# A selective-scan layer: the step size by one Softplus activation with a table of its own, in place of four activations and a VectorE combination

**Profiler page.** The page is one execution under the profiler, slowest core; times in us unless marked ns, Lnnn a source line. Parts: engine busy times, 40 slices in busy tenths (PEclk is TensorE's granted clock), DMA queues, the critical chain, the costliest instruction groups (busy, mean ns, idle before and its releaser), DMA issues.

```text
span 2414.1 us, 19744 instructions
## 1 busy us (share of the span) xinstructions
PE 2274.9 (94%) x5404; PEld 974.2 (40%) x5404; DVE 2098.3 (87%) x2547; ACT 1295.6 (54%) x2306; POOL 2002.3 (83%) x869
## 2 busy tenths in 40 slices
PE   7999999999998999999999999999997699999999
PEld 4553344444443344333333344443333233333344
DVE  4424799999997999999999999999999999999971
ACT  4645466566655555665556555665556444444520
POOL 0003789999997999999999999999999999999960
PEclk9999999999999999999999999999999799998999
DMA  4436233222326633333336633333224522222234
GB/s 156 148 124 252 70 105 110 79 97 95 110 87 203 254 104 119 125 121 109 108 115 233 231 107 115 127 119 113 99 85 168 192 74 66 66 66 68 81 125 157
DMA packets 142845, 300.80 MB, mean 125 GB/s; under 512 B 22352, under 2 KB 45136, under 8 KB 138640
## 3 DMA queue, kind: packets, MB, share of 16 engines
q1 hardware_dynamic: 142736, 299.54, 36.7%
HBM read 227.92 MB, written 71.43 MB: 124 GB/s over the span
## 4 chain that ended last, share of the span: by engine, by line
PE 41%; DVE 24%; POOL 16%; issue 9%; ACT 7%; DMA 1%; SPq 0%; DVEq 0%; ACTq 0%; POOLq 0%
PE ps L574 18%; POOL hb L1338 10%; DVE hb L1193 8%; DVE da L1193 7%; PE ps L666 6%; PE ps L649 6%; POOL hb L1350 5%; DVE ps L1222 4%; ACT da L952 3%; PE ps L707 3%; DVE hb L1210 2%; PE da L574 2%; PE ps L539 1%; PE ps L601 1%; PE da L707 1%
## 5 line engine op out<-in xcount | busy, mean ns | idle before, releaser
L1338 POOL TENSOR_TENSOR hb<-dtu,bb 128x1024 f32<-128x1024 f32 x512 | 1193.5, 2358 | 40.0 <-DVE dtu L1178 39.7
L952 ACT ACTIVATE da<-ndt,aex 128x512 f32<-128x512 f32 x1024 | 682.0, 685 | 858.8 <-DVE hb L1210 603.3
L1350 POOL TENSOR_TENSOR hb<-hb,cb 128x1024 f32<-128x1024 f32 x352 | 828.9, 2358 | 113.5 <-ACT states L959 83.5
L666 PE MATMUL ps<-hb,idt 128*128 128x512 f32 x1024 | 489.4, 616 | 51.2 <-DVE hb L1210 26.1
L1193 DVE TENSOR_TENSOR_SCAN hb<-da,hb 128x512 f32<-128x512 f32 x384 | 454.6, 1210 | 39.5 <-ACT da L952 35.9
L1193 DVE TENSOR_TENSOR_SCAN hb<-da,states,hb 128x512 f32<-128x512 f32 x320 | 392.5, 1267 | 15.1 <-ACT da L952 14.0
L707 PE MATMUL ps<-yb,wo 128*128 128x512 f32 x858 | 390.6, 607 | 14.7 <-DVE xo L1247 14.7
L1222 DVE TENSOR_TENSOR ps<-ps,hb 128x512 f32<-128x512 f32 x512 | 347.8, 679 | 40.2 <-PE ps L666 31.6
L574 PE MATMUL ps<-xn,wx 128*128 128x512 f32 x768 | 345.6, 604 | 3.9 <-issue 3.9
L574 PE MATMUL ps<-xn,wg 128*128 128x512 f32 x768 | 342.5, 596 | 4.4 <-ACT fo L887 4.4
L666 PEld LDWEIGHTS ps<-hb,idt 128*128 128x128 f32 x1024 | 192.7, 194 | 323.8 <-issue 213.0
(11 more groups left out here) (137 smaller groups left out, 1745.6 us busy)
## 6 DMA issues: line engine op xcount, KB each, us to landing
wx<-w_in SPq DMA_DIRECT2D x64, 512.0 KB, 3.7
wo<-w_o SPq DMA_DIRECT2D x58, 512.0 KB, 3.5
wg<-w_g SPq DMA_DIRECT2D x48, 512.0 KB, 3.6
u_d<-uo SPq DMA_DIRECT2D x64, 256.0 KB, 2.0
ui<-u_d SPq DMA_DIRECT2D x64, 256.0 KB, 3.2
bb<-bc_d SPq DMA_DIRECT2D x16, 1024.0 KB, 8.3
cb<-bc_d SPq DMA_DIRECT2D x16, 1024.0 KB, 6.7
sgi<-sg_d SPq DMA_DIRECT2D x64, 256.0 KB, 3.6
```

What stands on the lines that cost most here:

```text
L666: ins = mm(p_y, idt[:], hb[:, q, n, :], start=(q == 0 and n == 0), stop=(q == PE_U[c] - 1 and n == U - 1))
L952: f(da[:, n, :], ndt[:, gs % 2, :], ACT.Exp, scale=aex[:, gs % 2, k:k + 1]).then_inc(act_da, 1)
L1338: nc.gpsimd.tensor_tensor(hb[:, q], w, bb[:, q * U:(q + 1) * U, :], ALU.mult).then_inc(pool_b, 1)
L1350: nc.gpsimd.tensor_tensor(hb[:, q], hb[:, q], cb[:, q * U:(q + 1) * U, :], ALU.mult).then_inc(pool_c, 1)
```

**Timings so far.**

| what | value |
|---|---|
| median of 3 runs | 2411.3 us (2410.2 to 2412.83) |
| the profiled execution | 2416.36 us, span 2414.1 us |
| granted TensorE clock, mean | 0.974 of full speed |
| busy PE / DVE / ACT / POOL | 2274.9 / 2098.3 / 1295.6 / 2002.3 us |
| same, 800 to 1300 us | 483.3 / 488.6 / 292.7 / 483.4 of 500 us |
| same, 1900 to 2350 us | 420.6 / 422.1 / 204.4 / 423.1 of 450 us |
| chain that ended last | PE 41%, DVE 24%, POOL 16%, issue 9%, ACT 7% |
| largest wait of ACT | L952 for DVE L1210, 603.3 us in 159 waits |

**Task.**

```python
dt = softplus(ts @ W_dt.T + b_dt)            # (token, channel)
A = -exp(A_log)                              # (channel, state)
def step(state, inp):
    dt_t, B_t, C_t, u_t = inp
    dA = exp(dt_t[..., None] * A)
    state = state * dA + (dt_t * u_t)[..., None] * B_t[:, None, :]
    y = einsum('bdn,bn->bd', state, C_t)
    return (state, y)
...
y = (ys + x * D) * silu(gate)
return y @ W_out.T                           # then joined with a feed-forward branch
```

**Change tried.** Softplus is one activation of the matmul's result, written back over it, with its own table loaded ahead of it. The result is now positive; the sign goes into the 16 rates, which ScalarE negates with a small Copy. In most slots the softplus stands inside `finish`, after the gates, so that one table load is added there; where there is no `finish`, and at the chunk borders, it is framed by two loads. VectorE's combination `neg_dt` is gone, and its product with `u` has no sign.

```diff
-            def z_first(gs):
+            def step_size(gs):
                 b = ws[:, gs % WS, SP_B:SP_B + 1]
                 act.wait_ge(pe_z, gs + 1)
                 act.wait_ge(ld_s[gs % WS], 16 * (gs // WS + 1))
-                if gs > 0:
-                    act.wait_ge(dve_nd, gs)
-                f(lg[:], p_z, ACT.Abs, bias=b).then_inc(act_ab, 1)
-                f(p_z, p_z, ACT.Relu, bias=b).then_inc(act_rl, 1)
-
-            def z_second(gs):
-                act.wait_ge(act_ab, gs + 1)
-                f(lg[:], lg[:], ACT.Exp, scale=-1.0).then_inc(act_ex, 1)
+                nc.scalar.preload_act_table_set("softplus")
+                f(p_z, p_z, ACT.Softplus, bias=b).then_inc(act_sp, 1)
+
+            def rates(gs):
                 f(aex[:, gs % 2, :], ws[:, gs % WS, SP_A:SP_A + N], ACT.Exp).then_inc(act_ae, 1)
-                act.wait_ge(act_ex, gs + 1)
-                f(lg[:], lg[:], ACT.Ln, bias=eps[:, 2:3]).then_inc(act_lg, 1)
-
-            def z_third(gs):
-                act.wait_ge(dve_nd, gs + 1)
+                act.wait_ge(act_sp, gs + 1)
                 nc.scalar.copy(ndt[:, gs % 2, :], p_z).then_inc(act_nd, 1)
+                act.wait_ge(act_ae, gs + 1)
+                f(aex[:, gs % 2, :], aex[:, gs % 2, :], ACT.Copy, scale=-1.0).then_inc(act_na, 1)
...
-            def finish(t, gs):
+            def finish(t, gs, z):
                 nc.scalar.preload_act_table_set("silu_and_others")
                 x_out(t)
...
                 if t >= LAG:
                     save(gs, 0)
+                if z:
+                    step_size(gs + 1)
                 nc.scalar.preload_act_table_set("natural_log_exp_and_others")
...
                 exps(gs, 0)
                 if t > LAG and lagged(t - 1):
-                    finish(t - 1, gs)
+                    finish(t - 1, gs, not rows)
+                elif t > XT and more:
+                    step_size(gs + 1)
+                    nc.scalar.preload_act_table_set("natural_log_exp_and_others")
                 elif t == LAG:
                     save(gs, 0)
                 exps(gs, 1)
                 if rows:
                     raw_rows(t // MT - 1)
-                if more and not rows:
-                    z_first(gs + 1)
                 exps(gs, 2)
                 save(gs, 1)
                 if rows:
                     roots(t // MT - 1)
-                elif more:
-                    z_second(gs + 1)
+                elif more and t > LAG:
+                    rates(gs + 1)
                 exps(gs, 3)
                 save(gs, 2)
                 if t == LAG:
-                    finish(t - 1, gs)
+                    finish(t - 1, gs, True)
+                    rates(gs + 1)
...
                 exps(gs, 4)
                 save(gs, 3)
-                if more and not rows:
-                    z_third(gs + 1)
-                elif rows:
-                    z_first(gs + 1)
-                    z_second(gs + 1)
+                if rows:
+                    step_size(gs + 1)
+                    nc.scalar.preload_act_table_set("natural_log_exp_and_others")
+                    rates(gs + 1)
...
-            def neg_dt(gs):
-                dve.wait_ge(act_lg, gs + 1)
-                dve.wait_ge(act_rl, gs + 1)
-                v.scalar_tensor_tensor(p_z, p_z, -1.0, lg[:], ALU.mult, ALU.subtract).then_inc(dve_nd, 1)
...
-                v.scalar_tensor_tensor(dtu[:, gs % 2, :], p_z, -1.0, ui[:, gs % 2, :], ALU.mult, ALU.mult).then_inc(dve_dt, 1)
+                v.tensor_tensor(dtu[:, gs % 2, :], p_z, ui[:, gs % 2, :], ALU.mult).then_inc(dve_dt, 1)
...
-                    if q == (5 if rows else 3) and gs + 1 < XT:
-                        neg_dt(gs + 1)
```

More of the change, by code:

```diff
@@ L176, in build @@
         sgi = sb("sgi", [P, 2, T])
-        lg = sb("lg", [P, T])
         ndt = sb("ndt", [P, 2, T])
@@ L268, in build @@
         pe_f, act_fc, act_f = (sem(n) for n in ("pe_f", "act_fc", "act_f"))
-        pe_z, act_ab, act_rl, act_ex, act_ae, act_lg, dve_nd, act_nd, dve_dt = (
-            sem(n) for n in ("pe_z", "act_ab", "act_rl", "act_ex", "act_ae", "act_lg", "dve_nd", "act_nd", "dve_dt"))
+        pe_z, act_sp, act_ae, act_na, act_nd, dve_dt = (
+            sem(n) for n in ("pe_z", "act_sp", "act_ae", "act_na", "act_nd", "dve_dt"))
         act_da, pool_b, dve_sc, act_h, dve_h, pool_c, dve_m = (
@@ L943, in exps @@
                     act.wait_ge(act_nd, gs + 1)
-                    act.wait_ge(act_ae, gs + 1)
+                    act.wait_ge(act_na, gs + 1)
                 pg, pq = (gs, q - 1) if q > 0 else (gs - 1, NU - 1)
@@ L1001, in _ @@
                     x_in(t)
-                    z_first(0)
-                    z_second(0)
-                    z_third(0)
+                    step_size(0)
+                    nc.scalar.preload_act_table_set("natural_log_exp_and_others")
+                    rates(0)
                     act.wait_ge(r_pe, 2)
@@ L1049, in _ @@
                     f_copy(t - 1)
-                if rows:
-                    z_third(gs + 1)
                 exps(gs, 7)
@@ L1269, in _ @@
                 conv(MT, k)
-            neg_dt(0)
             dt_u(0)
```

**Estimate beforehand.** The prediction took a ring of ScalarE and VectorE, with little slack, to hold the kernel where the change acts. Its sum was 2411 + 44 (middle slots) + 35 (last 15) = 2490 us, stated as 2488, range 2455 to 2510.

**Effect.** Change in run time: +3.6%.

The kernel after takes 2500.69 us (median of 4 runs, 2496.85 to 2502.74), the kernel before 2411.85 us (4 runs, 2410.2 to 2412.83): a ratio of 1.0365, 95% interval 1.0352 to 1.0378, or 89 us more. The two profiled executions are 2499.09 and 2416.36 us, so that the traces show 83 of the 89 us.

A forecast was written before the change was run, and what follows sets the result against it.

The forecast's parts named there:

- The delay in the middle slots: Before the second pair's scan in 44 middle slots: load and softplus delay VectorE in full, 1.93 us each.
- The last 15 slots: Two loads and a softplus behind its matmul delay the second pair's scan: 2.35 us net per slot, 35 us.
- VectorE's saving in the middle slots: The combination removed from VectorE was counted as 0.67 us gained in each of 44 middle slots.
- the waits that give way: First 14 middle slots: other small VectorE waits, on TensorE and ScalarE, shrink and take 11 us off the loss.
- The rival way to a faster kernel: Second pair: VectorE arrives late enough to hide ScalarE's longer stay; about 2390 us; chance of faster by over 0.2%: 0.04.
- a ring: ScalarE writes a pair's decays, VectorE scans them, the next pair retakes both buffers; claimed to have little slack for a gap.

**Why the prediction was right in direction and place, and wrong in two terms that nearly cancelled.**

**The outcome and its cause.** The change made the kernel 89 us slower, 2500.7 us against 2411.9. The cause is the table loads that the Softplus brings, nearly all of them standing where VectorE waits for ScalarE: between the decays of the first pair of states in a slot (pair 0) and those of pair 1, which ScalarE writes and VectorE scans. One load was added there in each of 44 slots (the middle slots) and two in each of the last 15. With a Relu in place of the Softplus and without 82 of the 83 added loads the kernel took 2410.5 us, as much as before. That the place makes the loss, and not ScalarE's work, is shown by moving the step size of the 44 middle slots to where ScalarE idled for VectorE: the kernel took 2457.2 us, 43 us less, with 44 loads more.

**The delay in the middle slots: right in 29 of 44.** The forecast was that in every middle slot VectorE already waits for the decays of pair 1, so that load and softplus, 1.93 us, delay it in full. In the first and the last chunk of the middle that holds: VectorE's idle time there went from 0.16 to 2.13 us (in the very first of these slots from 3.18 to 5.53). In the 15 slots of the second chunk it does not. VectorE did not wait at that place before, and after the change it waits 0.79 us in one slot and 1.30 us in the next, by turns. A slot of that chunk, before and then after (VectorE, from the product with the gate to the scans of pair 1):

```profile
1005.19 0.69 DVE L1236 TENSOR_TENSOR sgi<-ps,sgi 128x512 f32<-128x512 f32 x1
1005.80 2.45 DVE L1193 TENSOR_TENSOR_SCAN hb<-da,states,hb 128x512 f32<-128x512 f32 x2
```

```profile
1021.29 0.69 DVE L1228 TENSOR_TENSOR sgi<-ps,sgi 128x512 f32<-128x512 f32 x1
1023.29 2.46 DVE L1185 TENSOR_TENSOR_SCAN hb<-da,states,hb 128x512 f32<-128x512 f32 x2 [1.30 <-ACT da L947]
```

**The last 15 slots: right.** The forecast was a serial chain of matmul, load, softplus, load and decay, 3.0 us later than before, less VectorE's 0.67 us, 35 us in all. VectorE waits 3.04 us there, and slots 46 to 63 grew by 34.6 us. With the first load issued ahead of the wait for the matmul these slots took 19.1 us less, which is the load of 1.28 us, 15 times. The 0.67 us counts here: with an instruction of that length put back on VectorE, a slot with the same wait of 3.55 us for the decays took 30.69 us instead of 30.09. Over all of these slots it cost only 3.4 us and not 10, as ScalarE's waits for TensorE were shorter in that run.

**The term that was counted and is worth nothing: VectorE's saving in the middle slots.** The forecast took 0.67 us for the removed combination from each of the 44 middle slots, 29 us. The combination had stood where ScalarE prepares the convolution and VectorE would have waited for the decays of pair 4; without it VectorE idles 0.60 us at that place. With an instruction of the same length put back a slot took 35.16 us as against 35.17, and the whole kernel 2504.9 us, 4 us more for 42.6 us of work.

**The term that was too small: the waits that give way.** The forecast took off 11 us, and only in the first 14 middle slots, as small waits of VectorE could shrink. There it was right in kind and about right in size: before, VectorE idled 0.36 us before pair 3 and 0.45 us for TensorE in such a slot, and after, neither. But waits gave way behind them too. In the second chunk the slack before pair 1 took up 1.1 or 0.6 us of the delay (1.93 less the waits of 0.79 and 1.30). In the last chunk of the middle every second slot had the 0.36 us before pair 3, and three of them also a wait of 2.4 us for TensorE's sums ahead of an add, where 0.5 to 1.0 us is left after; these second slots grew by 0.8 us on average. Only slots between them, which had neither, grew by the whole delay (33.80 to 35.78 us, 1.98 us).

**How near the middle came, and why that is partly luck.** The three groups of middle slots, with the forecast in brackets, grew by 12.3 (6.6), 16.3 (18.9) and 19.9 us (18.9), and the two slots at the chunk borders between them by 2.5 us (0): 51.0 us where 44 were forecast. The full delay, 1.93 us for 44 slots, would be 85 us. The 44 slots grew by 48.5, so some 36 us gave way, where the forecast had 11 us of waits and 29 us of VectorE's saving, 40 in all. One term was 29 us too large and the other 25 us too small.

**The rest of the distance.** Forecast was 2488 us, measured 2501, 13 us more. The middle accounts for 7 us of it. Another 2 us are that the forecast's own sum was 2490, and 1 that the kernel before took 2411.9 us and not 2411. The stretch ahead of the first slot became 3 us shorter. The other 6 us are that the profiled execution of before was 4.5 us above its median and that of after 1.6 us below, so that the traces show 83 us and the medians 89.

**The rival way to a faster kernel** was that VectorE reaches the second pair late enough to hide ScalarE's longer stay, which needs slack of 1.9 us there. In the first and the last chunk of the middle there was none, as VectorE already waited 0.16 us. In the second chunk there was some, 1.1 us in one slot and 0.6 us in the next, which shortened the loss and was too little to hide it.

**What a change of table costs.** The Trainium skill, page "ScalarE: Activation LUTs", section "What ACT_TABLE_LOAD costs", gives about 1283 ns for a load and a drain of about 1380 ns beside it, some 2.66 us for a switch. The trace agrees with the first (1283 ns for every load). It does not show the second: the load starts 0.01 to 0.02 us after the instruction before it has ended, and the next activation starts 1.29 to 1.30 us after the load's start, so the measurement decides, and a switch takes 1.3 us here. The same page, section "Step-by-step: what each stage is for", says that the elements pass at one rate whatever the function, and only the switch differs; the trace agrees, with 662 ns for the Softplus and 656 ns for a Relu at its place.

**What to carry to other kernels.**

Before an activation is changed for one of another table set, look at what its engine's neighbours wait for at that place. Between two instructions of a ring a load cost 1.1 us of its 1.28 on average here, and next to nothing (7 us for 44 slots) where its engine waited for another. Put a load ahead of the wait for the activation's input, not behind it; that alone was worth 24 us. Removed work counts as gained only where nothing else keeps its engine waiting at that point: see what would end last once it is gone. And read the wait in a slot of every chunk before it is multiplied: the wait of 0.16 us seen in one slot was not there in 15 of the 44.

**What the runs showed of the hardware that was not expected.**

In the last 15 slots of the kernel after, ScalarE's wait for the step size's matmul soon alternates between 2.3 us and 3.7 to 5.0 us. The granted clock of TensorE in three stretches of that part (windows: from:to length, PE busy, granted clock, DMA share, GB/s) shows what goes with the longer wait:

```profile
2295.00:2300.60 5.60, 1.98 (x4) 1.00 0.00 0
2300.70:2305.20 4.50, 4.50 (x6) 0.62 0.00 0
2328.00:2334.00 6.00, 4.07 (x9) 1.00 0.00 0
```

In the second stretch the mean is 0.62, so most of it ran at the lower level, 1.2 GHz; TensorE had been busy for 1.98 us of the 5.60 us ahead of it. Four matmuls of the sums took 3.44 us there and 1.98 us in the slot after, at 2.4 GHz, and the step size's matmul waits behind them:

```profile
2300.69 3.44 PE L665 MATMUL ps<-hb,idt 128*128 128x512 f32 x4 [2.90 <-DVE hb L1202]
...
2331.91 1.98 PE L665 MATMUL ps<-hb,idt 128*128 128x512 f32 x4 [1.82 <-DVE hb L1202]
```

The kernel before had such slow sums too (3.78 us from 2055.54 us on, at a granted clock of 0.50, and 1.98 us from 2141.38 us on).

In the run with an instruction of 0.67 us put back on VectorE the long wait came in 4 of 14 slots, in the kernel after in 7 of 14, and ScalarE waited 44.2 us instead of 49.7 us for the matmul before the load. As an estimate, 5.5 of the 10 us that the instruction adds there come back in this way. Why TensorE's clock stayed up more often in that run is not known. What TensorE did just before does not settle it: at 2306.12 us of that run the four matmuls also came after a gap of 2.90 us and after 1.98 us of work in 5.62 us, and they took 1.98 us, at a granted clock of 1.00.
